# Six feed-forward tiles spread over the second value-weight stage of a pre-norm transformer layer

### Which function is being tuned?

```python
def attn(x):
    mu, var = mean(x, -1), mean(square(x - mu), -1)
    h = (x - mu) / sqrt(var + 1e-5) * norm_w + norm_b
    q, k, v = split(h @ qkv_w.T + qkv_b, 3)          # each (L, D)
    w = softmax(einsum('ncq,nck->nqk', q, k / sqrt(2048)), axis=2)   # (D, D): over channels
    a = einsum('nqk,nck->ncq', w, v)
    return a @ proj_w.T + proj_b + x

def ffn(x):
    h = round(256 * (x @ w1 + b1)) / 256
    h = gelu by linear interpolation between 33 breakpoints on [-4, 4], 0 below, h above, rounded to 1/256
    return round(256 * (h @ w2 + b2)) / 256

x = x + attn(layernorm(x))
x = x + ffn(layernorm(x))
```

### Which lines change?

Six of the 32 `ffn1` tiles of chunk 0 (NE = 6) are issued in the second sequence's N stage, one behind its first four tiles and then one after every second slot. They have two PSUM banks of their own, so that the N tiles rotate over six banks and not eight; the value-bias row comes in slot 4 and not in slot 8. VectorE and ScalarE do the whole chain of these tiles between the evictions of the N stage, in pairs of buffers that lie over the projection and softmax weights, and the results go to `ye`; a DMA copies them to `yt` during the output stage. The transposed input of chunk 0 is loaded ahead of the residual tiles. GpSimd loads the second eight pieces of the first weight together, then two pieces of the second weight behind the M stage and four when the six tiles are done, both before its first `add_row`, and the last two after the output stage. The diff, cut; the edits left out put `kb_of(n)` and its like, and `n_bank`, in the place of the plain indices, and move `ffn1`.

```diff
+NE = 6
+RB_SLOT = [8, 4]
...
+def n_bank(b, s):
+    return [4, 5, 6, 7, 2, 3][s % 6] if b == 1 else s % 8
...
+def n_slot(b, i):
+    if b == 1:
+        return i if i < 4 else i + 1
+    return i if i < 8 else i + 2
...
+def n_tile_of(b, s):
+    return s if s < RB_SLOT[b] else s - 2 + b
...
 def h_bank(n):
+    if n < NE:
+        return n % 2
     return 4 + (n % 4 if n < 32 else n % 2)
...
-        rb_off = [OFF_N + 14336, OFF_BVR, OFF_EZ, OFF_EZ + 2048, OFF_RING + 10240]
+        rb_off = [OFF_N + 14336, OFF_BVR, OFF_RING + 10240, OFF_EZ, OFF_EZ + 2048]
...
+        kbe = [sb(f"kbe{i}", [128, 512], I32, OFF_P + 8192 + 2048 * i) for i in range(2)]
+        gae = [sb(f"gae{i}", [128, 512], F32, OFF_P + 12288 + 2048 * i) for i in range(2)]
+        gbe = [sb(f"gbe{i}", [128, 512], F32, OFF_GW + 2048 * i) for i in range(2)]
+        rbe = [sb(f"rbe{i}", [128, 512], I32, OFF_GW + 4096 + 2048 * i) for i in range(2)]
+        ye = sb("ye", [128, NE, 512], BF16, OFF_GW + 8192)
+
+        def kb_of(n):
+            return kbe[n % 2] if n < NE else kb[(n - NE) % 3]
+
+        def ga_of(n):
+            return gae[n % 2] if n < NE else ga[(n - NE) % 3]
+
+        def gb_of(n):
+            return gbe[n % 2] if n < NE else gb[(n - NE) % 3]
+
+        def rbits_of(n):
+            return rbe[n % 2] if n < NE else rbits[(n - NE) % 5]
...
+                    if b == 1 and m == 11:
+                        s.wait_ge(S["pe_out"], 24)
+                        s.wait_ge(S["a_i"], NE)
+                        s.dma_start(out=yt[:, 0:NE, 0, :, :].rearrange("p r t k -> p r (t k)"), in_=ye[:]
+                                    ).then_inc(S["d_ye"], 16)
...
-            for u in range(UNIT["T", 1, 6], UNIT["O", 1, 6]):
+            for u in range(UNIT["T", 1, 6], UNIT["O", 1, 0]):
                 load(u)
             s.wait_ge(S["g_zt"], 24)
             s.wait_ge(d_z2st[0], 128)
@@ -348,6 +389,8 @@
             load_z2cm(0, range(4))
...
             s.wait_ge(S["pe_s"], 16)
             load_z2cm(0, range(4, 8))
+            for u in range(UNIT["O", 1, 0], UNIT["O", 1, 6]):
+                load(u)
             out_stores(1)
...
-            def n_stage(b):
-                ring_banks = XB[b] + YB[b]
...
+            def ffn1(c, ft):
+                n = 32 * c + ft
...
+                elif 2 <= n < NE:
+                    t.wait_ge(S["a_k"], n - 1)
...
+            def n_tile(b, s):
+                if s == RB_SLOT[b]:
...
+            def n_stage_1():
+                n_first(1)
+                t.wait_ge(d_z2cm[0], 128)
+                ffn1(0, 0)
+                for s in range(4, 17):
+                    if s >= 6:
+                        wait_n_slot(1, s - 6)
+                    n_tile(1, s)
+                    if s % 2 == 1 and s < 15:
+                        ffn1(0, (s - 3) // 2)
...
+                    if b == 1 and m == 0 and d == 0:
+                        t.wait_ge(S["a_k"], NE)
...
+                if c == 0 and ft == 0:
+                    t.wait_ge(S["d_ye"], 16)
...
-                t.wait_ge(d_z2cm[c % 2], 128 * (c // 2 + 1))
-                for ft in range(32):
+                if c >= 1:
+                    t.wait_ge(d_z2cm[c % 2], 128 * (c // 2 + 1))
+                for ft in range(NE if c == 0 else 0, 32):
                     ffn1(c, ft)
...
-            for i in range(9):
-                if i < 4:
-                    n_evict(1, 2 * i + 1)
-                elif i == 4:
-                    rb_evict(1)
-                else:
-                    n_evict(1, 2 * i - 1)
             v.tensor_scalar(out=b1x[:], in0=b1c, scalar1=256.0, scalar2=None, op0=ALU.mult).then_inc(S["v_set"], 1)
-            out_stage(1)
...
             def low_bits(n):
                 v.wait_ge(S["a_k"], n + 1)
-                if n >= 5:
+                if n < NE:
+                    if n >= 2:
+                        v.wait_ge(S["a_i"], n - 1)
+                elif n >= NE + 5:
                     v.wait_ge(S["a_i"], n - 4)
-                elif n == 4:
+                elif n >= NE + 3:
+                    v.wait_ge(d_z2st[n - NE - 3], 256)
+                elif n == NE + 2:
                     v.wait_ge(S["a_tl"], 32)
-                elif n >= 2:
-                    v.wait_ge(d_z2st[n - 2], 256)
...
+            def early_bits(n):
+                low_bits(n)
+                high_bits(n)
+
+            def early_values(n):
+                difference(n)
+                weigh(n)
+                interpolate(n)
+
+            n_evict(1, 1)
+            n_evict(1, 3)
+            early_bits(0)
+            rb_evict(1)
+            for k in range(1, NE):
+                early_bits(k)
+                early_values(k - 1)
+                n_evict(1, 2 * k + 3)
+            early_values(NE - 1)
+            n_evict(1, 15)
+            out_stage(1)
...
-            for n in range(259):
+            for n in range(NE, 259):
                 if n < 256:
...
                     a.wait_ge(S["g_zt"], 8 if b == 0 else 32)
                     a.wait_ge(S["v_rows"], 6 * (b + 1))
                 a.activation(out=nn[:, i // 2, 512 * (i % 2):512 * (i % 2 + 1)],
-                             in_=bank((XB[b] + YB[b])[s % 8]), func=AF.Copy,
+                             in_=bank(n_bank(b, n_slot(b, i))), func=AF.Copy,
                              scale=nwc[:, i // 2:i // 2 + 1]).then_inc(S["a_n"], 1)
...
-                if n >= 3:
-                    a.wait_ge(S["a_g"], n - 2)
-                a.activation(out=kb[n % 3][:], in_=bank(h_bank(n)), func=AF.Identity,
+                if n >= NE + 3 or 2 <= n < NE:
+                    a.wait_ge(S["a_g"], n - (2 if n >= NE else 1))
...
+                if n < NE:
+                    a.activation(out=ye[:, n, :], in_=rbits_of(n)[:], func=AF.Copy, scale=1.0).then_inc(S["a_i"], 1)
+                    return
...
-                        hidden(0)
+                        hidden(NE)
...
-            for i in range(0, 16, 2):
-                n_evict(1, i)
-                if i == 8:
-                    store_row(1)
-                elif i == 12:
+            n_evict(1, 0)
+            n_evict(1, 2)
+            hidden(0)
+            store_row(1)
+            for k in range(1, NE):
+                n_evict(1, 2 * k + 2)
+                if k == 2:
                     spread_row(1)
+                if k >= 2:
+                    activations(k - 2)
+                hidden(k)
+                gelus(k - 1)
+            activations(NE - 2)
+            n_evict(1, 14)
+            gelus(NE - 1)
+            activations(NE - 1)
             out_stage(1)
-            hidden(1)
+            hidden(NE + 1)
             normalise2(1, 31)
-            gelus(0)
-            for n in range(2, 260):
+            gelus(NE)
+            for n in range(NE + 2, 260):
                 if n < 256:
                     hidden(n)
                 if n < 257:
                     gelus(n - 1)
-                if n >= 4:
+                if n >= NE + 4:
                     activations(n - 4)
...
+            g_.wait_ge(d_z2cm[0], 128)
             g_.wait_ge(S["pe_mv"], 2)
-            for i in range(8, 12):
+            g_.wait_ge(S["pe_s"], 16)
+            for i in range(8, 16):
                 load_w1(i)
-            g_.wait_ge(S["pe_s"], 16)
-            for i in range(12, 16):
-                load_w1(i)
+            g_.wait_ge(S["pe_m"], 32)
+            for k in range(2):
+                load_w2a(k)
+            g_.wait_ge(S["a_i"], NE)
+            for k in range(2, 6):
+                load_w2a(k)
             g_.wait_ge(S["d_rbb"], 32)
             add_row(1, 0)
...
-            for k in range(8):
+            g_.wait_ge(S["d_ye"], 16)
+            for k in range(6, 8):
```

More of the change, by code:

```diff
@@ L216, in bank16 @@
             return pf[:, 512 * i:512 * (i + 1)].bitcast(BF16)
-        names = ["d_const", "d_nwb", "d_nbb", "d_rows", "d_pb", "d_rbst", "d_rbb", "d_b2", "d_ms", "d_w2b", "d_half", "d_half1",
+        names = ["d_const", "d_nwb", "d_nbb", "d_rows", "d_pb", "d_rbst", "d_rbb", "d_b2", "d_ms", "d_w2b", "d_half", "d_ye", "d_half1",
                  "pe_g", "pe_mt", "pe_tr", "pe_t1", "pe_sum", "pe_mv", "pe_s", "pe_m", "pe_n", "pe_rb", "pe_out",
@@ L510, in wait_n_slot, with w1_col, n_first @@
             def wait_n_slot(b, s):
-                if s == 8:
+                if s == RB_SLOT[b]:
                     t.wait_ge(S["v_rb"], b + 1)
                 else:
-                    j = s if s < 8 else s - 2
+                    j = n_tile_of(b, s)
                     t.wait_ge(S["v_n"] if j % 2 else S["a_n"], 8 * b + j // 2 + 1)
-            def n_stage(b):
-                ring_banks = XB[b] + YB[b]
+            def w1_col(ft, j):
+                o = 512 * (j % 2) + 128 * (ft % 4)
+                return slice(o, o + 128)
+            def ffn1(c, ft):
+                n = 32 * c + ft
+                if n >= 34:
+                    t.wait_ge(S["a_k"], n - 1)
+                elif n >= NE + 4:
```

(109 more changed lines are left out.)

### What did one profiled run look like?

The page is one execution under the profiler, slowest core; times in us unless marked ns, Lnnn a source line. Parts: engine busy times, 40 slices in busy tenths (PEclk is TensorE's granted clock), DMA queues, the critical chain, the costliest instruction groups (busy, mean ns, idle before and its releaser), DMA issues.

```text
span 1329.8 us, 22035 instructions; the slowest of 8 cores (1324.0 to 1329.8 us)
## 1 busy us (share of the span) xinstructions
PE 1305.1 (98%) x6270; PEld 595.6 (45%) x6270; DVE 1034.0 (78%) x1673; ACT 813.4 (61%) x1303; POOL 572.0 (43%) x430
## 2 busy tenths in 40 slices
PE   7999999999999799999999999999999999999998
PEld 3544454444444344444444444444444444444443
DVE  7376755633268799988988898898898889889884
ACT  6336624625156887676676667667667666666760
POOL 4734777466056101444344443444434434433430
PEclk9999999999999899999999999999999999999999
DMA  9995579699988893200310220130031022002003
GB/s 281 174 230 178 165 219 297 215 266 240 129 232 309 147 165 79 72 24 17 88 56 17 57 72 17 36 107 17 17 92 53 17 57 72 21 29 78 19 17 111
DMA packets 85578, 149.13 MB, mean 112 GB/s; under 512 B 40740, under 2 KB 41036, under 8 KB 85460
## 3 DMA queue, kind: packets, MB, share of 16 engines
q1 hardware_dynamic: 78244, 121.51, 30.6%
q0 software_dynamic: 6912, 25.17, 12.0%
q10 hardware_dynamic: 304, 1.06, 0.6%
HBM read 122.52 MB, written 41.97 MB: 124 GB/s over the span
## 4 chain that ended last, share of the span: by engine, by line
PE 90%; DVE 3%; DMA 3%; issue 2%; ACT 2%; POOL 0%; ACTq 0%; SPq 0%; DVEq 0%; POOLq 0%
PE pf L675 32%; PE pf L705 17%; PE pf L688 16%; PE pf L389 5%; PE pf L564 5%; PE pf L428 4%; PE pf L454 3%; PE pf L506 3%; PE pf L548 2%; PE pf L527 1%; DVE mx L857 1%; DMA x1scr<-xo 1%; DMA z2scr<-z2b 1%; DMA rbscr<-rbb 1%; DVE bn L924 0%
## 5 line engine op out<-in xcount | busy, mean ns | idle before, releaser
L1495 POOL TENSOR_TENSOR gb<-gb,ga 128x512 f32<-128x512 f32 x224 | 321.0, 1433 | 476.4 <-ACT gb L1247 476.4
L1052 DVE SCALAR_TENSOR_TENSOR rbits<-ga,gb 128x512 int32<-128x512 f32 x256 | 288.9, 1129 | 0.3
L1237 ACT ACTIVATE kb<-pf,b1x 128x512 int32<-128x512 f32 x256 | 174.9, 683 | 175.9 <-PE pf L675 175.1
L688 PE MATMUL pf<-w2a,yt 128*128 128x512 bf16 x1024 | 257.4, 380 | 9.1 <-ACT yt L1255 9.0
L705 PE MATMUL pf<-w2b,yt 128*128 128x512 bf16 x1024 | 252.6, 379 | 0.1
L675 PE MATMUL pf<-z2cmA,w 128*128 128x512 bf16 x1024 | 242.1, 381 | 0.0
L675 PE MATMUL pf<-z2cmB,w 128*128 128x512 bf16 x1024 | 241.9, 379 | 0.0
L1047 DVE SCALAR_TENSOR_TENSOR gb<-rbits,gb 128x512 f32<-128x512 int32 x256 | 225.3, 880 | 0.0
L1246 ACT ACTIVATE ga<-kb 128x512 f32<-128x512 int32 x256 | 159.7, 624 | 84.4 <-DVE rbits L1052 82.9
L1247 ACT ACTIVATE gb<-kb,c 128x512 f32<-128x512 int32 x256 | 181.5, 709 | 0.0
L1029 DVE TENSOR_SCALAR rbits<-kb 128x512 int32<-128x512 int32 x256 | 114.4, 447 | 79.5 <-ACT kb L1237 77.5
(11 more groups left out here) (112 smaller groups left out, 1090.5 us busy)
## 6 DMA issues: line engine op xcount, KB each, us to landing
ring<-xs SPq DMA_DIRECT2D x48, 512.0 KB, 6.7
ring<-xt_h SPq DMA_DIRECT2D x32, 512.0 KB, 14.0
x1scr<-xo SPq DMA_DIRECT2D x32, 512.0 KB, 4.1
xh<-x1scr SPq DMA_DIRECT2D x64, 256.0 KB, 2.8
ys<-xh SPq DMA_DIRECT2D x64, 256.0 KB, 2.1
z2scr<-z2b SPq DMA_DIRECT2D x32, 256.0 KB, 2.9
w<-w_h POOLq DMA_DIRECT2D x16, 512.0 KB, 15.5
xin<-xs SPq DMA_DIRECT2D x14, 512.0 KB, 13.9
```

The source lines that it names most:

```text
L688: mm = t.matmul(bank(tt), y_tile(c, ft, tt), w2[0][:, ft, :], start=(ft == 0), stop=(ft == 31))
L1052: v.scalar_tensor_tensor(out=rbits[n % 5][:], in0=ga[n % 3][:], scalar=256.0, in1=gb[n % 3][:], op0=ALU.mult, op1=ALU.add).then_inc(S["v_h ...
L1237: a.activation(out=kb[n % 3][:], in_=bank(h_bank(n)), func=AF.Identity, bias=b1x[:, n % 32:n % 32 + 1], scale=256.0).then_inc(S["a_k"], 1)
L1495: g_.tensor_tensor(out=gb[n % 3][:], in0=gb[n % 3][:], in1=ga[n % 3][:], op=ALU.subtract).then_inc(S["g_d"], 1)
```

### How fast was the old version?

| | |
|---|---|
| time, median of 3 (lowest, highest) | 1330.91 us (1328.82, 1580.45) |
| profiled execution, its time | 1331.53 us |
| span of its slowest core, of all cores | 1329.8 us, 1324.0 to 1329.8 us |
| TensorE matmul busy | 1305.1 us, 98% |
| VectorE busy | 1034.0 us, 78% |
| ScalarE busy | 813.4 us, 61% |
| GpSimd busy | 572.0 us, 43% |
| chain that ended last, share of TensorE | 90% |

### What was predicted before the run?

TensorE was taken as the limit except at the seam into the feed-forward part. The terms -14 + 3 + 2 + 4 = -5 us gave 1326 us, range 1316 to 1335 us, with 0.94 on within 2%.

### Faster or slower?

Change in run time: +0.6%.

The kernel with the change took 0.6% longer than the kernel before: ratio 1.006, 95% interval 1.0047 to 1.0074, some 8 us. Three of its seven executions took 1337.60 to 1338.43 us, where 1326 us was forecast and 1335 us was the upper end of the range; the other four, at 1360 us and above, fell into a slower state of the chip that the kernel before shows too, and the ratio leaves such executions of both kernels out. Over all seven executions the median is 1360.11 us (1337.60 to 1484.70), beside 1330.91 us (1327.85 to 1580.45) of the kernel before.

A forecast was written before the change was run, and what follows sets the result against it.

The forecast's parts named there:

- The hole at the start of the feed-forward part: Seam into the feed-forward part: finished early tiles fill TensorE's 9.0 us wait; some 14 us won, 2 to 4 us of waiting left.
- the clock and the gaps: Around the feed-forward seam: the lower granted clock costs about 3.6 us more, small gaps about 2 us, both counted as winnable.
- The chain of VectorE and ScalarE passes behind the sixth early tile: Start of the output stage: VectorE's remaining 9.5 us of work gives the first output tile its last operand 1.5 to 2.5 us late.
- GpSimd's four load issues: Before the first bias addition: four weight-piece issues take 2.5 to 7 us; output tile 2 waits 2 to 6 us.
- The clock: Granted clock falls to 0.87 and 0.75 at the feed-forward seam, costing about 3.6 us; in the slower case, in the output stage too.
- The way to the other side: Output stage: GpSimd's issues block until transfers land, it stands still for 10 us, the clock falls, the gap is moved; 1336 us.

### Why was the prediction wrong?

The main cause of the slowdown is that four pieces of the second weight (0.52 MB each, converted on the way) are loaded at the start of the output stage, where the 16 DMA engines were already busy 0.91 of the time; the stores of the first output tiles then landed late, and TensorE waited for the buffers that they free. With these four loads put behind the output stage and all else of the change kept, the kernel took 0.9983 of the kernel before (0.9972 to 0.9994), where the whole change took 1.006 (1.0047 to 1.0074). With four such loads put into the kernel before, ahead of the output stage's first bias addition and without any early tile, it took 1.0075 (1.0049 to 1.0101).

1. *The hole at the start of the feed-forward part is filled, worth 14 us less 3 us of new waiting.* The way it works was right and the size too large. On core 4 chunk 0 gained 8.6 us and not 11. Its waits for activations fell from 9.0 to 2.6 us, inside the 2 to 4 us forecast; that is 6.4 us, and 2.2 us are left for the clock and the gaps, which the forecast had at 3.6 and about 2 us, the gaps without a row to show them. Core 4 was also the slowest core of its profile and had the longest wait of all there: in the kernel before the eight cores waited 5.7 to 9.0 us, 7.6 us on the mean, and with the change 2.7 us. On two of the eight the wait before was mostly for the second weight and not for activations, as on core 2:

```profile
PE pf L688 <- DMA w2a<-w_h: 6.4, 1, 6.4
```

   With the four loads put behind the output stage, chunk 1 began some 3.5 us earlier than in the kernel before on the mean of the cores (512.6 against 516.2 us). That is what the rest of the change is worth after its own late chain: the six early tiles and the two weight pieces that are still loaded early. Their shares were not told apart.

2. *The chain of VectorE and ScalarE passes behind the sixth early tile ends late and delays the first output tile by 1.5 to 2.5 us.* Right: TensorE waited 1.9 us for the last eviction on core 4, 1.8 to 2.2 us by core.

3. *GpSimd's four load issues delay the additions, 2 to 6 us of waiting.* This step failed. The issues took 2.17 us, a little under the 2.5 to 7 us forecast, and TensorE's wait ahead of output tile 2 was 2.5 us, inside the range; 1.1 us of it stay when the loads are put behind the output stage. But the loads were priced as instructions of GpSimd alone. Their price as transfers was left out: 3.3 us of all 16 engines for a piece, 13 us for four. The kernel before used 0.91 of DMA time in 48 us of its output stage, which leaves some 4 us. The surplus, 9 us by this estimate from the queue shares, would have to lengthen the stage unless something else gives way; the measured price of the four loads is 6.9 us of output-tile waits on the mean of the cores (9.1 us with them, 2.2 us without). On core 4 it came up as one wait: the store of the first output tile landed 16.7 us after its issue and not 5.7 us or less, the residual of tile 4 needs its buffer, and TensorE stood still for 8.4 us. With two pieces the longest wait on that core was 4.4 us; with none, 1.1 us. When the same four loads were issued behind the first three additions and not ahead of them, the kernel took 1.0068 (1.0047 to 1.009), so GpSimd's order was not the cause.

   The Trainium skill states the ground of this in DMA: Bandwidth & Descriptors, section Issuing engines are not separate DMA queues: transfers started by ScalarE, SyncE or GpSimd run on the same 16 DMA engines and interleave. The traces agree: from 390 to 410 us GpSimd's loads took 68.2% of the 16 engines' time and SyncE's queue 32.1%, and the store landed between the loads, about 1 us ahead of the last of them.

4. *The clock.* Its fall was named only for the side that did come about, and its price behind a new wait was left out of the sum. Behind the 8.4 us hole the granted clock was 0.53, close to the level of 1.2 GHz, and eleven matmuls took 4.0 us where they take 2.4 us at the full clock. The wait and the clock went together: with the loads behind the output stage, no core's mean clock was below 0.999.

5. *The way to the other side.* The prediction named a standstill of some 10 us in the output stage with a lower clock, 1336 us, and had the size nearly right (1337.60 to 1338.43 us). Its reason, issues that block GpSimd until transfers land, was wrong: GpSimd was through with them in 2.17 us and what was held up were the stores. That the number came out near is luck.

Summed on core 4: 1.9 + 2.5 + 8.4 + 0.2 us of waits in the output stage, less the 1.3 us there before, are 11.7 us; the lower clock adds about 1.6 us (4.0 - 2.4), which makes 13.3 of the 13.5 us that the N and output stage lost. Chunk 0 gave back 8.6 us; the rest is the 4.9 us by which that core fell behind. On the mean of the cores chunk 1 began 6.9 us later (523.1 against 516.2 us): 8.7 us more waiting of the output tiles for `xo`, 2.0 us for the last eviction and 4.9 us less at the feed-forward part make 5.8 us of it; the rest was not itemised.

What stays open: whether the loads could have gone into the 8 us just before, 382 to 390 us, where the DMA share was 0.18. They wait there for the six tiles, whose buffers lie over the place of these pieces. That was not tried. Nor was it told apart how much of the price is the engines' total time and how much the place of the loads just beside the first stores; the same loads in the middle of the output stage were not run.

### What carries over to other kernels?

A load has two prices, the issue on its engine and its time on the DMA engines: take the second from the queue table (share of 16 engines times the window, over the pieces) and hold it against one minus the DMA share of the stage it goes into. Here 48 us at a DMA share of 0.91 left some 4 us, room for about one piece of 3.3 us, though TensorE bounded the stage; by this estimate two pieces are 2 to 3 us over and four 9 us, and they cost 3.0 and 6.9 us of waits. Where stores free a ring of a few buffers, their landing time is part of the loop, and here the first sign of full DMA engines was ScalarE, off the critical path, waiting for a store. A hole that is to be won back is read on all cores (here 9.0 us on the slowest, 7.6 us on the mean).

### What did the runs show of the hardware?

- A 0.5 MB store from SyncE's queue landed in 5.7 us or less in a stage with a DMA share of 0.91. It landed 12.7 us after its issue with two converting loads of GpSimd's queue issued ahead of it and 16.7 us with four (17.2 us with four such loads in the kernel before).
- The four loads, issued from 387.3 to 389.5 us, landed one after another, 7.1 to 22.1 us after their issue, and the store, issued 4 to 6 us behind them, came in at 410.0 us, ahead of the last of them (411.1 us). From 390 to 410 us the two queues moved nearly the same number of packets, 575 and 531, and of MB, 2.10 and 1.97, but GpSimd's took 68.2% of the engines' time and SyncE's 32.1%.
- A converting load of 0.52 MB took 3.3 us of all 16 DMA engines (15.1 us for 2.38 MB); SyncE's queue took 3.1 us for a whole MB (43.1 us for 14.10 MB). Per byte that the queue table counts the converting load is about twice as dear; its source is float32 and its target bfloat16, so it reads two bytes for each that it writes.
- From 390 to 408 us, while the weight pieces were on their way, the engines moved 192 to 220 GB/s at a full DMA share, and 317 to 330 GB/s from 408 us on: the share shows that they are full, the rate alone does not.
